# One-hot rows of a MoE slot table as broadcast comparisons, and experts' numbers read in groups of eight

**Trace summary.** The page is one execution under the profiler, slowest core; times in us unless marked ns, Lnnn a source line. Parts: engine busy times, 40 slices in busy tenths (PEclk is TensorE's granted clock), DMA queues, the critical chain, the costliest instruction groups (busy, mean ns, idle before and its releaser), DMA issues.

```text
span 471.4 us, 9987 instructions
## 1 busy us (share of the span) xinstructions
PE 375.8 (80%) x3627; PEld 266.6 (57%) x3627; DVE 257.1 (55%) x630; ACT 225.8 (48%) x380; POOL 228.7 (49%) x285
## 2 busy tenths in 40 slices
PE   1997889999999999888885336999995999997000
PEld 0564344545454545436774116999994999996000
DVE  3542856678777867603876972433331334332493
ACT  5443056777787777872975001333331233334145
POOL 3000035666756766671586023666662666653140
PEclk9999558999999999989985556999997999999555
DMA  8889603663555444325374002233321223321815
GB/s 277 303 273 269 180 2 93 181 164 107 161 139 151 137 133 137 91 91 178 102 215 132 0 14 66 88 94 91 91 91 46 79 90 94 96 73 56 315 42 178
DMA packets 46530, 60.33 MB, mean 128 GB/s; under 512 B 5082, under 2 KB 36058, under 8 KB 46490
## 3 DMA queue, kind: packets, MB, share of 16 engines
q1 hardware_dynamic: 41978, 47.44, 33.6%
q0 software_dynamic: 4512, 12.33, 8.8%
HBM read 40.78 MB, written 18.74 MB: 126 GB/s over the span
## 4 chain that ended last, share of the span: by engine, by line
PE 64%; DVE 17%; DMA 7%; ACT 4%; issue 4%; SPq 1%; POOL 1%; ACTq 0%
PE ps L1132 14%; PE ps L1145 13%; PE ps L978 8%; PE ps L943 8%; PE ps L964 7%; PE ps L899 5%; DVE m L692 4%; PE ps L946 3%; PE ps L1120 2%; DVE w L878 2%; PE ps L987 2%; DMA hold_q<-mrow 2%; DVE hold_v L812 1%; DMA hold_q<-maskb 1%; DMA w<-y_scr 1%
## 5 line engine op out<-in xcount | busy, mean ns | idle before, releaser
L692 DVE TENSOR_REDUCE m<-ps 128x1 f32<-128x512 f32 (+3 forms) x176 | 102.9, 635 | 42.7 <-PE ps L946 42.6
L491 POOL DMA_INDIRECT hold_v<-x_scr,gidx x47 | 45.7, 972 | 62.9 <-PE ps L1120 38.8
L560 ACT ACTIVATE w<-ps 128x1024 f32<-128x1024 f32 (+1 forms) x64 | 58.5, 916 | 35.3 <-PE ps L964 35.3
L449 POOL TENSOR_SCALAR_AFFINE_SELECT w<-w 128x256 f32<-128x256 f32 x64 | 26.1, 408 | 100.7 <-ACT w L560 100.7
L1145 PE MATMUL ps<-w,wqkv 128*128 x564 | 70.5, 276 | 5.6 <-issue 5.5
L1132 PE MATMUL ps<-hold_q,w 128*128 128x128 bf16 x1128 | 73.6, 224 | 0.1
L844 DVE TENSOR_TENSOR wqkv<-wqkv 128x512 bf16<-128x512 f32 x47 | 32.6, 694 | 75.3 <-ACT wqkv L616 75.3
L943 PE MATMUL ps<-w,hold_q 66*128 66x512 bf16 (+3 forms) x256 | 65.9, 328 | 5.9 <-DMA hold_q<-maskb 2.9
L616 ACT ACTIVATE wqkv<-ps 128x512 f32<-128x512 f32 x47 | 28.1, 598 | 85.6 <-PE ps L1132 85.6
L1132 PEld LDWEIGHTS ps<-hold_q,w 128*128 x1128 | 67.9, 101 | 0.4 <-DVE hold_q L840 0.4
L1145 PEld LDWEIGHTS ps<-w,wqkv 128*128 128x128 bf16 x564 | 53.7, 99 | 11.8 <-issue 5.6
(11 more groups left out here) (134 smaller groups left out, 498.0 us busy)
## 6 DMA issues: line engine op xcount, KB each, us to landing
hold_w<-W_dram SPq DMA_DIRECT2D x32, 512.0 KB, 4.9
q_scr<-w SPq DMA_DIRECT2D x16, 256.0 KB, 2.7
k_scr<-w SPq DMA_DIRECT2D x16, 256.0 KB, 3.1
hold_q<-q_scr SPq DMA_DIRECT2D x16, 256.0 KB, 3.8
w<-k_scr SPq DMA_DIRECT2D x16, 256.0 KB, 4.5
w<-y_scr SPq DMA_DIRECT2D x4, 1024.0 KB, 9.0
ax<-xT_dram SPq DMA_DIRECT2D x4, 512.0 KB, 7.5
x_scr<-hold_q SPq DMA_DIRECT2D x4, 512.0 KB, 3.9
```

What stands on the lines that cost most here:

```text
L491: pool.indirect_dma_start(xg[:, j % XRING, :], None, x1_scr, bass.IndirectOffsetOnAxis(ap=gidx[:, j:j + 1], axis=0)).then_inc(xg_in[j % XR ...
L560: act.activation(dst, src, ACT.Exp, scale=1.0 / HD ** 0.5).then_inc(exp_done, 1)
L692: dve.tensor_reduce(m8[:, g % 2, heads[0]:heads[-1] + 1, i], bank, X, ALU.max).then_inc(bank_free, 1)
```

**Old kernel.**

| what | value |
|---|---|
| median of 3 runs | 472.83 us |
| the profiled execution's own time | 473.17 us |
| its span | 471.4 us |
| PE busy, share of the span | 375.8 us, 80% |
| DVE busy | 257.1 us, 55% |
| ACT busy | 225.8 us, 48% |
| POOL busy | 228.7 us, 49% |
| chain that ended last: PE, DVE, DMA, issue | 64%, 17%, 7%, 4% |

**Task.**

```python
x = _layernorm(x + attention(x, w_qkv, w_o))            # causal softmax attention
logits = x @ router_w                                   # 2048 x 16
top_vals, top_ids = jax.lax.top_k(logits, 2)
probs = jax.nn.softmax(top_vals, axis=-1)
combine = zeros(T, 16).at[arange(T)[:, None], top_ids].add(probs)
for e in range(16):
    h = jax.nn.silu(x @ W1[e]) @ W2[e]
    out = out + combine[:, e:e + 1] * h
x = _layernorm(x + out)
```

**Patch.** All comparisons of one kind become few VectorE operations with broadcast operands: one for the tiles (`in_tile`), four for the slots (`place`, one for each batch of four token tiles). The pair's number is multiplied in afterwards, its first part by VectorE (two operations) and its second by ScalarE (15). The positions are reduced straight to whole numbers, and two small steps fall away. The experts' numbers are made ready ahead of the comparisons; TensorE's sequencer reads the first four and works out tile 0's addresses ahead of the table's matmuls, and reads the others eight at a time, at tiles 2, 10, 18, 26, 34 and 42. Three semaphores take the place of the one that counted pairs.

```diff
...
 BRING = 3
 XRING = 4
 BEHIND = 7
-LOADS = (0, 24, 48)
+LOADS = (0, 4, 12, 20, 28, 36, 44, 47)
 
 F32 = mybir.dt.float32
 BF16 = mybir.dt.bfloat16
...
         aT = hold_v[:, 0:1024].rearrange("p (c n) -> p c n", c=KC)
         r1 = [v.rearrange("p (i n) -> p i n", i=QT) for v in (hold_v[:, 2048:3072], hold_q[:, 3072:4096])]
         anyb = hold_v[:, 4096:4224].bitcast(BF16).rearrange("p (t e) -> p t e", e=E)
-        place = hold_v[:, 0:2048].bitcast(BF16).rearrange("p (n s) -> p n s", n=PAIRS)
-        tile_of = hold_v[:, 2048:3584].bitcast(BF16).rearrange("p (n a j) -> p n a j", n=PAIRS, a=2)
+        place = hold_v[:, 0:2048].bitcast(BF16).rearrange("p (k t s) -> p k t s", k=TOPK, t=TT)
+        tile_of = hold_v[:, 2048:3584].bitcast(BF16).rearrange("p (a k t j) -> p a k t j", a=2, k=TOPK, t=TT)
+        in_tile = hold_q[:, 2304:3072].bitcast(BF16).rearrange("p (k t j) -> p k t j", k=TOPK, t=TT)
         pos = hold_q[:, 2048:2304].rearrange("p (t e) -> p t e", e=E)
         x1T = hold_v[:, 3072:4096].rearrange("p (c n) -> p c n", c=KC)
         x1hl = hold_q[:, 0:1024].bitcast(BF16).rearrange("p (i n) -> p i n", i=QT)
...
         topi = sb("topi", [P, QT, 8], U32)
         hot = hold_q[:, 1024:1536].rearrange("p (t k e) -> p t k e", t=TT, k=TOPK)
         prod = hold_q[:, 1536:2048].rearrange("p (t k e) -> p t k e", t=TT, k=TOPK)
-        posf = sb("posf", [P, TT, TOPK], F32)
-        posu = sb("posu", [P, 2, TT, TOPK], U32)
-        hi_f = sb("hi_f", [P, TT, TOPK], F32)
-        lo_f = sb("lo_f", [P, TT, TOPK], F32)
+        posu = sb("posu", [P, 3, TOPK, TT], U32)
         gate = sb("gate", [P, TT, TOPK], F32)
         gtmp = sb("gtmp", [P, 2, TT], F32)
         e_i = sb("e_i", [P, E], I32)
...
                     act.copy(high, stage).then_inc(wch_hi, 1)
             act.wait_ge(gexp_in, B)
             act.activation(gtmp[:, 1, :], gtmp[:, 0, :], ACT.Exp).then_inc(gexp, 1)
+            act.wait_ge(tile_rdy, 1)
+            for b in range(B):
+                for t in range(max(QT * b, 1), QT * (b + 1)):
+                    ins = act.mul(tile_of[:, 1, :, t, :], in_tile[:, :, t, :], float(TOPK * P * t))
+                ins.then_inc(batch_rdy, 1)
 
             def expert_tile(j, k, free):
...
                                           ps[:, 7, 0:TT * E].rearrange("p (t e) -> p t e", e=E), ALU.mult, ALU.add))
             step(dve.tensor_tensor(prod[:, :, :, :], hot[:, :, :, :],
                                    pos[:, :, :].unsqueeze(2).to_broadcast([P, TT, TOPK, E]), ALU.mult))
-            step(dve.tensor_reduce(posf[:, :, :], prod[:, :, :, :], X, ALU.add))
-            step(dve.tensor_copy(posu[:, 0, :, :], posf[:, :, :]))
+            with nc.allow_low_precision(reason="whole numbers"):
+                step(dve.tensor_reduce(posu[:, 0, :, :].rearrange("p k t -> p t k"), prod[:, :, :, :], X, ALU.add))
             step(dve.tensor_scalar(posu[:, 1, :, :], posu[:, 0, :, :], 7, None, ALU.logical_shift_right))
-            step(dve.tensor_copy(hi_f[:, :, :], posu[:, 1, :, :]))
-            step(dve.scalar_tensor_tensor(lo_f[:, :, :], hi_f[:, :, :], -float(P), posf[:, :, :], ALU.mult, ALU.add))
-
-
-            for t in range(TT):
-                for k in range(TOPK):
-                    n = TOPK * t + k
-                    dve.tensor_scalar(place[:, n, :], iota_b[:, :], lo_f[:, t, k:k + 1], None, ALU.is_equal)
-                    ins = dve.tensor_scalar(tile_of[:, n, 0, :], iota_b[:, 0:J], hi_f[:, t, k:k + 1], tok_f[:, k:k + 1],
-                                            ALU.is_equal, ALU.mult)
-                    if t > 0:
-                        ins = dve.tensor_scalar(tile_of[:, n, 1, :], iota_b[:, 0:J], hi_f[:, t, k:k + 1], float(TOPK * P * t),
-                                                ALU.is_equal, ALU.mult)
-                    ins.then_inc(pair_rdy, 1)
+
+
+            dve.tensor_tensor(in_tile[:, :, :, :], iota_b[:, 0:J].unsqueeze(1).unsqueeze(1).to_broadcast([P, TOPK, TT, J]),
+                              posu[:, 1, :, :].unsqueeze(3).to_broadcast([P, TOPK, TT, J]), ALU.is_equal).then_inc(tile_rdy, 1)
+            dve.tensor_scalar(posu[:, 2, :, :], posu[:, 0, :, :], P - 1, None, ALU.bitwise_and).then_inc(plan, 1)
+            kk[0] += 1
+            dve.wait_ge(expert_at, 1)
+            dve.tensor_scalar(ei[0:1, 2:], ps[0:1, 6, TABLE:TABLE + J], float(E - 1), None, ALU.min).then_inc(ei_rdy, 1)
+            dve.wait_ge(tile_rdy, 1)
+            for k in range(TOPK):
+                dve.tensor_scalar(tile_of[:, 0, k, :, :], in_tile[:, k, :, :], tok_f[:, k:k + 1], None, ALU.mult).then_inc(token_rdy, 1)
+
+
+            dve.wait_ge(plan, kk[0])
+            for b in range(B):
+                tiles = slice(QT * b, QT * (b + 1))
+                dve.tensor_tensor(place[:, :, tiles, :], iota_b[:, :].unsqueeze(1).unsqueeze(1).to_broadcast([P, TOPK, QT, P]),
+                                  posu[:, 2, :, tiles].unsqueeze(3).to_broadcast([P, TOPK, QT, P]),
+                                  ALU.is_equal).then_inc(place_rdy, 1)
 
             table = ps[:, 7, TABLE:TABLE + J]
             dve.wait_ge(table_rdy, 1)
             step(dve.tensor_scalar(ei_tmp[:, :], table, -1.0, 0.0, ALU.add, ALU.max))
             dve.tensor_scalar(gidx[:, :], ei_tmp[:, :], 1, None, ALU.logical_shift_right).then_inc(gidx_rdy, 1)
-            dve.wait_ge(expert_at, 1)
-            dve.tensor_scalar(ei[0:1, 2:], ps[0:1, 6, TABLE:TABLE + J], float(E - 1), None, ALU.min).then_inc(ei_rdy, 1)
             step(dve.scalar_tensor_tensor(ef[:, :], table, 0.0, spare[:, :], ALU.is_equal, ALU.mult))
             dve.scalar_tensor_tensor(yidx[:, :], table, -1.0, ef[:, :], ALU.add, ALU.add).then_inc(yidx_rdy, 1)
...
 
             pe.wait_ge(expert_of, 1)
             pe.transpose(ps[0:1, 6, TABLE:TABLE + J], colf[0:J, 0:1], ident[0:J, 0:J]).then_inc(expert_at, 1)
-            for n in range(PAIRS):
-                pe.wait_ge(pair_rdy, n + 1)
-                parts = 1 if n < TOPK else 2
-                for a in range(parts):
-                    ins = pe.matmul(ps[:, 7, TABLE:TABLE + J], place[:, n, :], tile_of[:, n, a, :],
-                                    start=(n == 0 and a == 0), stop=(n == PAIRS - 1 and a == parts - 1))
-            ins.then_inc(table_rdy, 1)
-
-            pe.wait_ge(wch_lo, A_HALVES + E // 2)
-            pe.wait_ge(ei_rdy, 1)
-
             w1_bytes, w2_bytes = w1[:, :, :].bitcast(U8), w2[:, :, :].bitcast(U8)
 
             def at_expert(w, e, o, n, stationary):
...
             e = []
 
             def experts():
-                n, upto = len(e), min(LOADS[LOADS.index(len(e)) + 1], MOE_TILES)
+                n, upto = len(e), LOADS[LOADS.index(len(e)) + 1]
                 pe.load(number[n:upto], ei[0:1, n + 2:upto + 2])
                 e.extend(pe.snap(reg, min_val=0, max_val=E - 1) for reg in number[n:upto])
 
+            pe.wait_ge(ei_rdy, 1)
             experts()
             in_w1 = {b: w1_block(e[0], *b) for b in W1_BLOCKS}
             in_w2 = {b: w2_block(e[0], *b) for b in W2_BLOCKS}
+
+            pe.wait_ge(token_rdy, TOPK)
+            for b in range(B):
+                pe.wait_ge(place_rdy, b + 1)
+                pairs = [(t, k) for t in range(QT * b, QT * (b + 1)) for k in range(TOPK)]
+                for a in range(2):
+                    if a == 1:
+                        pe.wait_ge(batch_rdy, b + 1)
+                    for t, k in pairs:
+                        if a == 0 or t > 0:
+                            ins = pe.matmul(ps[:, 7, TABLE:TABLE + J], place[:, k, t, :], tile_of[:, a, k, t, :],
+                                            start=(a == 0 and (t, k) == (0, 0)), stop=(a == 1 and (t, k) == (TT - 1, TOPK - 1)))
+            ins.then_inc(table_rdy, 1)
+
+            pe.wait_ge(wch_lo, A_HALVES + E // 2)
             turn_tokens(0)
             turn_tokens(1)
             through_w1(0, in_w1)
```

More of the change, by code:

```diff
@@ L28 @@
 CONSTANTS = 16
-PAIRS = T // P * TOPK
 EPS = 1e-5
@@ L251, in post_norm_moe_layer @@
                                                       sem("gate_step"))
-        plan, expert_of, expert_at, pair_rdy, table_rdy, gidx_rdy, ei_rdy = (
-            sem("plan"), sem("expert_of"), sem("expert_at"), sem("pair_rdy"), sem("table_rdy"), sem("gidx_rdy"),
+        plan, expert_of, expert_at, tile_rdy, token_rdy, batch_rdy, place_rdy, table_rdy, gidx_rdy, ei_rdy = (
+            sem("plan"), sem("expert_of"), sem("expert_at"), sem("tile_rdy"), sem("token_rdy"), sem("batch_rdy"), sem("place_rdy"), sem("table_rdy"), sem("gidx_rdy"),
             sem("ei_rdy"))
```

**Predicted.** It took VectorE's comparisons before the first gather and the sequencer's reads, which idle TensorE, to bound the kernel: 472.8 - 9 (experts start earlier) - 2 (smaller lots) = about 462 us, with 455 to 468 holding it 8 times in 10.

**After the run.** New time over old: 0.9742, so faster.

The changed kernel takes 460.38 us (median of 4 runs, 458.77 to 461.99) against 472.83 us before (median of 4, 471.74 to 472.87). The ratio is 0.9742, 95% interval 0.9702 to 0.9782: faster by 2.6%, or 12.4 us.

The account below looks back on a forecast made before the run.

Parts of the forecast that it names:

- VectorE's part: Ahead of the first gather: broadcast operations at 1.03 us per 1024 elements plus 0.17; from 261.6 us, matmuls begin near 266.2.
- TensorE paces the table's matmuls: Table stage: 62 matmuls at half clock take 7.0 us against 3.6 for the other `place` operations; table ready near 273.3 us.
- The reads leave the path at the start: Between first gather and experts: 4.2 us of reads and addresses go, tile 1's gather gives back part; experts about 9 us earlier.
- The order of the reads: Start of the experts: the sequencer's work is done by the time the first gather lands, at 277.0 us.
- Lots of eight in the middle: During the experts: five lots stall PE perhaps 1.2 us each, 6 in all, last lot nothing, clock stays; about 2 us gained.
- The sum: Whole kernel: 472.8 - 9 at the experts' start - 2 in the middle = about 462 us.
- The way to slower that was named, 482 us: Every lot of eight drops the clock, 21.5 us for 8.2, and broadcast comparisons run at half rate; slower had chance 0.04.
- ScalarE's share: Table stage: ScalarE's 15 products run beside the other work; no time of their own was given.

**Why the prediction was right, and where it was not.**

The forecast was 462 us within 455 to 468, and 460.4 us was measured. The main cause was named: VectorE's chain of comparisons ahead of the first gather of tokens. Its 94 small comparisons took 16.1 us, and the five wide ones with two products take 7.0. From the reduction of the positions to the first gather it was 18.7 us and is 9.7 us. With the broadcast comparisons alone, and the reads left as they were, the kernel took 464.1 us, 8.6 us less than before; with the reads alone changed it took 469.4 us, 3.3 us less. The two sum to 11.9 of 12.4 us. The time came out inside the range although one step, the pace of the table's matmuls, was wrong and two sizes were off.

- **VectorE's part, right.** The sum took 1.03 us per 1024 elements plus 0.17 for a broadcast operation: 1.7 us for `in_tile`, the tile comparison of 1536 elements, and 1.2 for a `place`, one of the four slot comparisons. Measured were 1.76 and 1.14 (4.55 for four). The rate came from two tensor-tensor operations of 1217 and 692 ns, of which only the shorter has a broadcast operand; that one rate fits both kinds was assumed, and it held. The small steps and the two products of the pair's number, put at 1.4 us, took 0.85. The Trainium skill, page "VectorE: DVE Perf Modes", section "The TRN2 errata", has (N+151)/0.96 ns for a 32-bit tensor-tensor add, and an estimate by it is 1.76 us for 1536 elements; the 1.758 us measured here, on a comparison with a bf16 and a 32-bit operand, agree.
- **TensorE paces the table's matmuls, wrong.** This term was mis-sized: the 62 matmuls that sum the table, at half clock, were put at 7.0 us by the rate of 24 experts' matmuls in 2.72 us, which gives the table at 273.3 us of the span. Those have 128 moving columns and the table's have 48. At half clock (granted 0.50) 16 of them took 0.82 us, TensorE waited 0.32 us for VectorE ahead of each late batch, and the last ended at 269.5 us. So VectorE set the pace, and the gather started at 270.3, not 274.0 us. Of these 3.7 us, 2.6 are TensorE's term; VectorE's last comparison ended 1.15 us sooner than its own terms gave, 0.4 of it scatter ahead of the change. With all these matmuls doubled, 124 took 5.13 us, 0.041 us each, and only then did TensorE pace. The Trainium skill, page "TensorE: Matmul & The Clock Gate", section "Back-to-back issue gap", has N/1.2 ns on the slow clock as the gap of an isolated matmul of N columns, an estimate of 40 ns for 48; the 41 ns measured here, in a stream with a weight load for each matmul, agree with that gap.
- **The reads leave the path at the start, right in kind, the whole too small.** The 4.2 us between the gather's landing and TensorE's start were rightly put down to the sequencer's 24 reads of experts' numbers and tile 0's addresses: with the comparisons alone they stayed (4.1 us), with the reads alone changed they went (0.05 us). TensorE's first W1 matmul came 12.8 us earlier, not 9: 9.0 by the table, 3.4 by the reads (tile 1's gather gives back part of the 4.2, as forecast), 0.4 by scatter ahead of the change.
- **The order of the reads, not a cause.** The prediction relied on the sequencer being done with the first four reads while the comparisons ran. It was, but for some 0.2 us ahead of the first batch of table matmuls, off the path, and it need not be: with the four reads behind the table's matmuls the kernel took 460.2 us, the same. Four reads hide in the gather just as well. The first lot's size did most of it; numbers made earlier with 24 reads still in one lot were not run.
- **Lots of eight in the middle, half right.** The clock stayed at its upper level through each stall, as forecast (12 matmuls in 1.47 us behind it, 2.72 before). But the five lots cost about 1.46 us each (1.31 idle, 0.15 in the next matmuls), 7.3 us in place of the forecast 6, against 8.2 before. The last lot, of three, cost 0.09 us, where nothing was forecast. About 0.8 us came of it all, where 2 were forecast; and the clock's rise at the start of the experts took 0.25 us more.
- **The sum.** Too little at the start of the experts (9 us for 12.8) and too much in the middle (2 for 0.8) partly cancel, and that is luck: 11 us forecast, 12.4 measured between the medians (13.2 between the two profiled spans). The way to slower that was named, 482 us, did not come: neither did a lot of eight drop the clock, nor did a broadcast comparison run at half rate.
- **ScalarE's share.** The prediction had its 15 products of the pair's number's second part beside the rest; they ended at 266.0 us, ahead of the last two slot comparisons. Put back on VectorE they added 1.42 us to its chain and the kernel took 461.5 us. So this share is worth about 1.4 of the 9.0 us.

**What to carry to other kernels.**

Where a chain of many small operations on one engine feeds a stage, fewer and wider ones pay until another engine takes over the pace (here 7.0 us in place of 16.1, and TensorE took over only when its matmuls were doubled); ask of the next engine with a duration of the same shape, since at half clock a matmul of 48 columns took 0.041 us here and one of 128 columns 0.113. A sequencer's reads of values that steer addresses cost time of their own: read only what the first step needs, and the rest in lots small enough to hide behind queued work. Here lots of three instead of eight took the same kernel to 455.7 us.

**What the runs showed that was not expected.**

- A read of an expert's number costs TensorE's sequencer about 0.25 us (an estimate, with whatever else the sequencer does for a number in it): from the numbers' being made to the next matmul it took 7.4 us with 24 reads and 2.1 us with four (0.26 each), and a lot delays the experts by 0.24 us with three reads and 1.46 us with eight (0.24 each). By these two about half a microsecond of a lot hides behind queued matmuls. The idle time of 5.5 us with 23 reads against 1.3 with eight gives 0.28 each, so a single rate does not fit all lots.
- An idle stretch of TensorE of 1.3 us left the granted clock at its upper level (1.00) in all five cases; through one of 5.5 us it fell to 0.50, and the 12 matmuls behind took 2.72 us, both before and with the comparisons alone.
- From the first W1 to the first W2 matmuls of the experts took from 3.8 to 5.2 us in eight traces, by when the clock rose. It is 3.78 us with the table's matmuls doubled, where the clock had risen once already behind the table's last matmul (0.50 up to 271.3 us, 1.00 from 272 to 273) and fallen again before the first W1 matmul. But it is 3.77 us with lots of three too, where nothing changed ahead of that point, so no cause is shown. The 1.4 us are scatter as far as these runs tell.
- A small VectorE operation on one-hot rows came every 0.21 us with two scalars read from memory, 0.14 with one (both 48 wide), and 0.095 with none (96 wide). These were not isolated from one another.
